# A two-layer post-norm decoder on one core: the last stage runs its experts over tiles listed by expert, and the second self attention turns its probabilities through two banks

### What does this kernel compute?

```python
attn = jnp.einsum('bhid,bhjd->bhij', q, k)
attn = attn + jnp.take_along_axis(qL, idx, axis=-1)                     # relative positions, query side
attn = attn + jnp.swapaxes(jnp.take_along_axis(kL, idx, axis=-1), 2, 3) # key side
attn = jax.nn.softmax(attn, axis=-1)
out = jnp.einsum('bhij,bhjd->bhid', attn, v)
S = jax.vmap(lambda a, seg: jax.ops.segment_sum(a, seg, num_segments=NUM_BUCKETS))(a_t, rp)
out = out + jnp.einsum('inbh,hnd->bhid', S, rpe_v_table)
```

```python
mla_out = ao @ o_w + o_b
probs = jax.nn.softmax(mla_out @ router_w + router_b, axis=-1)
topw, topi = jax.lax.top_k(probs, TOPK)                     # TOPK = 2 of E = 8
topw = topw / (topw.sum(-1, keepdims=True) + 1e-08)
combine = jnp.sum(jax.nn.one_hot(topi, E, dtype=probs.dtype) * topw[..., None], axis=-2)
h1 = jax.nn.gelu(jnp.einsum('bsd,edf->ebsf', mla_out, w1) + b1[:, None, None, :], approximate=False)   # f = 512
h2 = jnp.einsum('ebsf,efd->ebsd', h1, w2) + b2[:, None, None, :]
return hs + 0.3 * jnp.einsum('bse,ebsd->bsd', combine, h2)
```

### Which lines change?

In the second self attention the PSUM bank for turned probabilities becomes two, and the two shared banks become one. The order of TensorE, ScalarE and VectorE inside a tick is laid out anew for this. In the last stage each token's two experts are found per sequence, while the attention runs; the attention output is kept in DRAM once for each pair of token and expert, not turned. A matmul with a triangle of ones ranks the pairs, and GpSimd writes each pair's number into a table in DRAM that is ordered by expert. After the attention, 71 tiles of up to 128 pairs of one expert follow: the tile's rows are gathered by an indirect DMA, turned by TensorE, multiplied with w1 and w2 of the tile's expert (chosen by a register), and scattered by an indirect DMA to DRAM. A last pass over the 16 sequences loads two rows for each token, weights and adds them, and normalizes.

```diff
-        R, o, oT = sc.sb("outT", [P, 2, S]), sc.sb("o", [P, NT, D]), sc.sb("oT", [P, DC, S])
+        R, o, oT = sc.sb("outT", [P, 2, S]), sc.sb("o", [P, 2, NT, D]), sc.sb("oT", [P, DC, S])
...
-        turn, avb = sc.ps("turned"), sc.ps("outT_sums")
-        misc = [sc.ps(f"misc{i}") for i in range(2)]
+        turn, avb, misc = [sc.ps(f"turned{i}") for i in range(2)], sc.ps("outT_sums"), sc.ps("misc")
...
-        place = {u: (misc[i % 2], dealt[i - 2] if i >= 2 else None) for i, u in enumerate(dealt)}
+        place = {u: (misc, dealt[i - 1] if i >= 1 else None) for i, u in enumerate(dealt)}
...
             def turn_probs(m, a):
                 pe.wait_ge(s_exp, 4 * m + a + 1)
-                if 4 * m + a:
-                    pe.wait_ge(s_wT, 4 * m + a)
+                if 4 * m + a >= 2:
+                    pe.wait_ge(s_wT, 4 * m + a - 1)
                 for jt in range(NT):
                     for t in range(NT):
-                        ins = nc.tensor.transpose(turn[:, jt * S + t * P:jt * S + (t + 1) * P], E[:, 4 * (m % 2) + a, t, jt * P:(jt + 1) * P], ident[:, :])
+                        ins = nc.tensor.transpose(turn[a % 2][:, jt * S + t * P:jt * S + (t + 1) * P], E[:, 4 * (m % 2) + a, t, jt * P:(jt + 1) * P], ident[:, :])
                 ins.then_inc(s_tr, 1)
...
             for n in ticks:
                 todo = {kind: [u for u in uses(n) if u[0] == kind] for kind in ("oT", "back", "KX", "V", "proj", "xT", "QX", "srT")}
-                for kind in ("oT", "back"):
+                for use in todo["back"]:
+                    shared(use)
+                if quad(n - 1):
+                    turn_probs(n - 1, 0)
+                for use in todo["srT"][0:1]:
+                    shared(use)
+                if quad(n - 1):
+                    turn_probs(n - 1, 1)
+                if quad(n):
+                    scores(n)
+                for use in todo["srT"][1:2]:
+                    shared(use)
+                if quad(n):
+                    skewed_keys(n)
+                for use in todo["KX"]:
+                    shared(use)
+                if quad(n - 1):
+                    turn_probs(n - 1, 2)
+                    turn_probs(n - 1, 3)
+                if quad(n - 3):
+                    weighted(n - 3)
+                for kind in ("oT", "V", "proj", "xT"):
                     for use in todo[kind]:
                         shared(use)
-                if quad(n):
-                    scores(n)
-                if quad(n - 1):
-                    turn_probs(n - 1, 0)
-                for kind in ("KX", "V", "proj", "xT"):
-                    for use in todo[kind]:
-                        shared(use)
-                if quad(n - 1):
-                    turn_probs(n - 1, 1)
                 if quad(n + 4):
                     position_rows(n + 4)
-                if quad(n - 1):
-                    turn_probs(n - 1, 2)
                 for use in todo["QX"]:
                     shared(use)
-                if quad(n - 1):
-                    turn_probs(n - 1, 3)
-                for use in todo["srT"]:
-                    shared(use)
-                if quad(n - 3):
-                    weighted(n - 3)
...
             for n in ticks:
+                if quad(n - 1):
+                    copy_turned(n - 1, 0)
+                    copy_turned(n - 1, 1)
+                if quad(n):
+                    probs(n, 0)
+                    probs(n, 1)
+                if quad(n - 1):
+                    copy_turned(n - 1, 2)
+                    copy_turned(n - 1, 3)
+                if quad(n):
+                    probs(n, 2)
+                    probs(n, 3)
                 if (s := seq(n - 8)) is not None:
                     act.wait_ge(s_oT, s + 1)
                     if s >= 1:
                         act.wait_ge(s_proj, s)
-                    nc.scalar.copy(oT[:, :, :], place["oT", s, 0][0][:, :].rearrange("p (c k) -> p c k", c=DC)).then_inc(s_oTs, 1)
-                if quad(n):
-                    probs(n, 0)
-                    probs(n, 1)
...
-                    probs(n, 2)
-                    probs(n, 3)
+                    nc.scalar.copy(oT[:, :, :], misc[:, :].rearrange("p (c k) -> p c k", c=DC)).then_inc(s_oTs, 1)
...
+        NJ, TOK, OUTSIDE = 2 * NB * S // P + E - 1, NB * S, 1 << 20
+        TAB = (E - 1) * TOK + (NJ + 1) * P
+        tokens = nc.dram_tensor("ff1_pairs_by_expert", (TAB, 1), U32, kind="Internal").ap()
+        mla = nc.dram_tensor("ff1_mla_by_pair", (2 * TOK, D), F32, kind="Internal").ap()
+        ye = nc.dram_tensor("ff1_expert_out_by_pair", (2 * TOK, D), F32, kind="Internal").ap()
+        fill, pair = sc.sb("outside", [P, TAB // P], U32), sc.sb("pair", [P, NB * NT, 2], U32)
...
+        xg, yt, yk = A.QA[:, 0, 0:3, :], A.QA[:, 1, 0:3, :], A.KT[:, :, :, :].rearrange("p j (t k) d -> p j t k d", k=2)
+        xgT = A.QA[:, :, 3, :].rearrange("p j (c r) -> p j c r", c=DC)
+        acc, y = mN, xT
         L = Norms(nc, sc)
...
+                sp.wait_ge(A.freed, A.evicted("rows", s))
+                for k in range(2):
+                    sp.dma_start(mla[2 * S * s:2 * S * (s + 1), :].rearrange("(t p k) d -> k p t d", k=2, p=P)[k, :, :, :],
+                                 mN[:, s % 2, :, :]).then_inc(s_mo[s % 2], 16)
+            sp.wait_ge(A.freed, len(at))
+            sp.dma_start(b1[:, :, :], W["L1_ffn_b1"].unsqueeze(0).broadcast_to([P, E, F])).then_inc(s_w, 16)
+            for i in range(2):
+                sp.wait_ge(s_pair[i], 64 * (NB // 2))
+            sp.wait_ge(s_tab, 1)
+            for j in range(NJ):
+                if j >= 8:
+                    sp.wait_ge(s_ys[(j - 8) % 3], 16 * ((j - 8) // 3 + 1))
+                row = nc.sync.value_load(ri[0:1, j:j + 1], min_val=0, max_val=TAB - P)
+                sp.dma_start(idt[:, j % 8:j % 8 + 1], tokens[bass.ds(row, P), :]).then_inc(s_id[j % 8], 16)
...
-            sp.wait_ge(A.freed, len(at))
+                sp.wait_ge(s_ys[i], 16 * len(range(i, NJ, 3)))
...
+                    sp.dma_start(yk[:, s % 2, :, :, :].rearrange("p t k d -> p t (k d)"), ye[2 * S * s:2 * S * (s + 1), :].rearrange("(t p k) d -> p t (k d)", k=2, p=P)).then_inc(s_yk[s % 2], 16)
...
+            pool.wait_ge(s_filled, 16)
+
+            def list_pairs(s):
+                pool.wait_ge(s_pos, s + 1)
+                for t in range(NT):
+                    for k in range(2):
+                        nc.gpsimd.indirect_dma_start(tokens[:, :], bass.IndirectOffsetOnAxis(ap=pos[:, s % 2, t, k:k + 1], axis=0),
+                                                     pair[:, NT * s + t, k:k + 1], None).then_inc(s_pair[s % 2], 16)
...
+                if s >= 5:
+                    list_pairs(s - 5)
+            for s in range(NB - 5, NB):
+                list_pairs(s)
+            for i in range(2):
+                pool.wait_ge(s_mo[i], 32 * (NB // 2))
+            for i in range(-2, NJ + 4):
+                if i + 2 < NJ:
+                    j = i + 2
+                    pool.wait_ge(s_id[j % 8], 16 * (j // 8 + 1))
+                    if j >= 3:
+                        pool.wait_ge(s_xt, j - 2)
+                    nc.gpsimd.indirect_dma_start(xg[:, j % 3, :], None, mla[:, :], bass.IndirectOffsetOnAxis(ap=idt[:, j % 8:j % 8 + 1], axis=0),
+                                                 bounds_check=2 * TOK - 1, oob_is_err=False).then_inc(s_xg[j % 3], 16)
+                if i >= 4:
+                    j = i - 4
+                    pool.wait_ge(s_yt, j + 1)
+                    nc.gpsimd.indirect_dma_start(ye[:, :], bass.IndirectOffsetOnAxis(ap=idt[:, j % 8:j % 8 + 1], axis=0), yt[:, j % 3, :], None,
+                                                 bounds_check=2 * TOK - 1, oob_is_err=False).then_inc(s_ys[j % 3], 16)
...
+                elif kind == "rows":
+                    for t in range(NT):
+                        ins = nc.tensor.matmul(A.misc[:, t * D:(t + 1) * D], oT2[:, t * P:(t + 1) * P], ow[:, :], start=True, stop=True)
+                    ins.then_inc(A.filled, 1)
+                elif kind == "rank":
+                    pe.wait_ge(s_oh, s + 1)
+                    counts = cnt[:, :, :].rearrange("p t e -> p (t e)")
+                    nc.tensor.matmul(A.misc[:, 0:NT * E], tri[:, :], counts, start=True, stop=True)
+                    nc.tensor.matmul(A.misc[:, NT * E:2 * NT * E], ones[:, :], counts, start=True, stop=True).then_inc(A.filled, 1)
...
-                    m = u - 1
-                    pe.wait_ge(s_g, 4 * (m + 1))
-                    if m >= 3:
-                        pe.wait_ge(s_acc, added((m - 3) // E, (m - 3) % E))
-                    for t in range(NT):
-                        for f in range(FC):
-                            ins = nc.tensor.matmul(w2_bank[m % 3][:, t * D:(t + 1) * D], h1(m, f)[:, t * P:(t + 1) * P],
-                                                   w2[:, m % E, f, :], start=(f == 0), stop=(f == FC - 1))
```

(160 more changed lines are left out.)

318 lines of the change are left out of this document (143 added, 175 removed).

### Where does the old version spend its time?

How to read it: one execution, slowest core, us unless ns; L and a number is a source line. 1 busy time by engine, 2 the same in 40 slices (tenths; PEclk the granted TensorE clock), 3 DMA queues, 4 the chain that set the end, 5 groups by cost and what they waited for, 6 DMA issues and landing times. The chain is left out here.

```text
span 6305.4 us, 116778 instructions
## 1 busy us (share of the span) xinstructions
PE 5451.3 (86%) x40900; PEld 4228.7 (67%) x40900; DVE 2946.4 (47%) x12708; ACT 2994.6 (47%) x7018; POOL 1693.0 (27%) x2043
## 2 busy tenths in 40 slices
PE   5999999969959999568888876999995888999999
PEld 3677777755547777456776764766773445888887
DVE  3766666735623443234444434777774444211111
ACT  2777777735633333134544443777773445222222
POOL 2666666641214443311112110222222000000000
PEclk6999999979979999789999998999997999999999
DMA  0000000000121111157777762222222000000000
GB/s 25 5 8 8 8 8 8 5 24 27 35 57 31 33 38 31 41 127 168 169 170 169 171 145 79 88 90 85 87 86 94 15 18 21 17 15 11 16 16 6
DMA packets 620482, 355.10 MB, mean 56 GB/s; under 512 B 260911, under 2 KB 610303, under 8 KB 619904
## 3 DMA queue, kind: packets, MB, share of 16 engines
q1 hardware_dynamic: 619904, 347.63, 21.5%
HBM read 220.01 MB, written 127.50 MB: 55 GB/s over the span
## 5 line engine op out<-in xcount | busy, mean ns | idle before, releaser
L2917 ACT ACTIVATE ff_E<-ff_scores,ff_b1T 128x256 f32<-128x256 f32 x384 | 161.2, 471 | 646.1 <-PE ff_scores L2843 646.1
L2552 ACT ACTIVATE xa_E<-xa_E,xa_neg_max 128x256 f32<-128x256 f32 x1024 | 436.8, 501 | 61.2 <-DVE xa_neg_max L2625 61.2
L2143 ACT ACTIVATE sa_E<-sa_E,sa_top 128x256 f32<-128x256 f32 x512 | 218.1, 498 | 423.2 <-DVE sa_top L2214 423.2
L2621 DVE CUSTOM_DVE_ANT_0 xa_E<-xa_scores,xa_mask 128x256 f32<-128x256 f32 x1024 | 373.1, 420 | 82.9 <-PE xa_scores L2486 81.9
L663 ACT ACTIVATE sa_probs<-sa_scores,sa_minus_top 128x64 f32<-128x64 f32 x1536 | 386.3, 342 | 0.2
L2843 PE MATMUL ff_scores<-ff_mlaT,ff_w 128*128 128x256 f32 x1536 | 355.1, 381 | 3.2 <-DMA ff_mlaT<-ff_mla_turned 3.2
L2843 PEld LDWEIGHTS ff_scores<-ff_mlaT,ff_w 128*128 128x128 f32 x1536 | 293.7, 191 | 43.7 <-issue 3.2
L2474 PE MATMUL xa_turned<-xa_ident,xa_E 128*128 128x128 f32 x2048 | 293.1, 280 | 23.0 <-DVE xa_wT L2608 10.4
L2865 PE MATMUL ff_scoresT<-ff_w,ff_E 128*128 128x256 f32 x1376 | 312.0, 380 | 0.0
L461 POOL TENSOR_TENSOR sa_kept<-sa_probs,sa_chosen 128x512 f32<-128x512 f32 x192 | 244.4, 1273 | 211.5 <-ACT sa_probs L663 201.7
L763 DVE MATCH_REPLACE8 sa_chosen<-sa_top,sa_scores 128x64 f32<-128x64 f32 x1536 | 300.7, 208 | 0.3 <-issue 0.2
(11 more groups left out here) (499 smaller groups left out, 14118.0 us busy)
## 6 DMA issues: line engine op xcount, KB each, us to landing
xa_mask<-in_mask_Bx16xSxS_ff_dram SPq DMA_DIRECT2D x256, 256.0 KB, 3.0
rpe_q_rows<-sa_rows_out SPq DMA_DIRECT2D x64, 512.0 KB, 3.3
rpe_k_rows<-sa_rows_out SPq DMA_DIRECT2D x64, 512.0 KB, 5.1
sa_sums<-rpe_sums SPq DMA_DIRECT2D x64, 512.0 KB, 4.8
sa_bq<-rpe_q_rows SPq DMA_DIRECT2D x192, 94.0 KB, 4.2
sa_bk<-rpe_k_rows SPq DMA_DIRECT2D x192, 94.0 KB, 4.1
rpe_sums<-sa_E SPq DMA_DIRECT2D x384, 47.0 KB, 2.2
ff_x<-act SPq DMA_DIRECT2D x48, 256.0 KB, 3.1
```

The costliest lines, as they stand in the source:

```text
L2143: ins = nc.scalar.activation(E[:, 4 * (m % 2) + a, t, :], E[:, 4 * (m % 2) + a, t, :], ACT.Exp, bias=top[:, m % 2, a, t:t + 1])
L2552: ins = nc.scalar.activation(e, e, ACT.Exp, bias=ntop[:, n % 4, i, t:t + 1], scale=1.0)
L2621: nc.vector.tensor_tensor_reduce(out=E[:, n % 6, t, :], in0=s_bank[n % 3][:, t * S:(t + 1) * S], in1=mask[:, g % 4, i, t, :], scale=1.0, s ...
```

### What were the times without the change?

| what | before |
|---|---|
| median of 3 runs | 6308.42 us (6307.63 to 6320.32) |
| the profiled execution's own time | 6307.13 us |
| its span | 6305.4 us |
| TensorE busy (PE) | 5451.3 us, 86% |
| VectorE (DVE) / ScalarE (ACT) / GpSimd (POOL) busy | 2946.4 / 2994.6 / 1693.0 us |
| landing of a load of `ff_x`, 256 KB | 3.1 us |
| TensorE idle before turning `sa_E`, put down to the copy of `sa_wT` | 107.6 us |

### What was expected?

It took TensorE to bound the last stage: 505 us of new parts against 915 saves 410 us, and the self attention saves 95. 6308 - 410 - 95 gives 5803 us, said as 5800, range 5670 to 5930.

### What happened to the run time?

The edit saved 10.0% of the run time.

| what | before | after |
|---|---|---|
| median | 6311.77 us (6307.63 to 6320.32, 4 runs) | 5683.17 us (5676.56 to 5692.5, 4 runs) |
| ratio | | 0.9004, 95% interval 0.8984 to 0.9023 |
| the profiled execution's own time, its span | 6307.13, 6305.4 us | 5692.5, 5690.8 us |
| TensorE busy | 5451.3 us | 4883.2 us |
| VectorE / ScalarE / GpSimd busy | 2946.4 / 2994.6 / 1693.0 us | 2957.1 / 2929.3 / 1850.3 us |

A forecast was written before the change was run, and what follows sets the result against it.

The forecast's parts named there:

- The tile: Last stage, each of 71 tiles of 128 rows: 4.35 us of passes and transposes plus 0.65 us, 5.0 us, together 355 us.
- The sum of passes: In a tile: the columns of 16 TensorE matmul passes of 0.216 us each, 3.45 us.
- The six transposes: In a tile: about 0.9 us, as four of them took 0.6 us in the self attention.
- the 0.65 us on top: In a tile: an estimate for loading the expert's number into a register and for waits.
- The gathers are hidden: In the tiles: gathers are issued three tiles ahead and should be hidden; no time was added for them.
- The parts around the tiles: Last stage, all estimates: 30 us before the first tile, 90 us for the last pass, 30 us added in the attention.
- The last pass over the 16 sequences: End of the last stage: 5.5 us for each sequence, where 1 MB moves for each, so 90 us.
- The attention's additions: Last stage's attention: 2 us a sequence for the second output product and the ranks, 30 us.
- The part replaced: TensorE-bound part of the old last stage, from 5381 to about 6300 us, some 915 us.
- The self attention: Second self attention: 1.5 us saved of a 16.3 us tick over 64 ticks, 95 us.
- the second bank removes most of the waits on copies: Self attention: TensorE waits up to 0.8 us for a copy; the shared bank brings other waits; net 1.5 us a tick.
- The way to the other side: Tiles: gather, products and scatter don't overlap; 13 us a tile, self attention unchanged, about 6465 us; slower by over 0.2%: chance 0.02.

### Why was the prediction right, and where it was not?

The measured 5683 us lies 117 us under the forecast of 5800 us and just inside its range, whose lower end is 5670. The direction and the order of the two gains were right: some 500 us from the last stage and 120 us from the self attention, against 410 and 95. But one of the two came by another way than the prediction said, so that its 95 us were near by luck.

The main cause of the outcome is that each token's two experts run instead of all eight, in a stretch where TensorE sets the time before and after. With the self attention put back as it was and the last stage changed, the kernel took 5806.2 us against 6316.8 before: 511 of the 629 us. The expert part went from 933.5 us with TensorE busy 912 us to 294.4 us of tiles with TensorE busy in all of the 282 us looked at.

**The tile, said to take 5.0 us: 4.10 us in the steady stretch.** The sum of passes was right: 16 of 0.216 us, 3.45 us. The six transposes took 0.65 us rather than 0.9, and the 0.65 us on top, for loading the expert's number and for waits, was not there at all: the load takes 0.30 us for each tile and the register operations behind it 0.15 us, in the queue of TensorE's weight loads, and TensorE shows no idle time beside them. At 71 tiles of 5.0 us the prediction has 355 us where 294.4 were measured, 60 us too much, half of the whole miss.

**The gathers are hidden: yes, but with little room.** GpSimd spends 1.02 us on each indirect DMA and a gather lands 2.8 us (median) after its issue. With half of the second product left out, a tile went from 4.06 to 3.68 us only, where TensorE's work fell by 0.86 us, and it waited for gathers. The Trainium skill, *DMA: Bandwidth & Descriptors*, section "Anatomy of one DMA", gives for a DMA on the GpSimd path a fit of 2.0 us plus its bytes over 436e3; for the 128 KB of a gather that would be an estimate of 2.3 us. The trace has 2.1 us at the shortest and 2.8 us in the median, so it agrees roughly and the median is longer.

**The parts around the tiles.** Said to be 30 us before the first tile: 29.2. The last pass over the 16 sequences, said to be 90 us: 77.1, or 4.8 us a sequence; the chain that ended last goes through its loads of two rows for each token, which land in 3.8 to 4.9 us. The attention's additions (second output product, ranks), said to be 30 us: 18.6 us at equal granted clock (529.0 us with the last stage alone changed against 510.4 us before, both at 0.92), and 35 us in the profiled execution of the change, whose clock was 0.89 there.

**The part replaced, said to be 915 us: 933.5 us.** It was read from the first product with w2 at 5381 us; the first with w1 is at 5371.9, and the last sequence's sum and norm reach to 6305.4.

**The self attention: size near, reason wrong.** The prediction gave the gain to the second turned bank (the PSUM bank that TensorE turns the probability tiles into), with some of it lost to the single shared bank, 1.5 us of a 16.3 us tick (the work of four heads). It gave the new order of the work no term at all. The tick fell by 1.96 us, from 16.22 to 14.26. The failed step is "the second bank removes most of the waits on copies": it does remove the wait for copies out of the turned bank, 55 us in 600, but with the new banks in the old order TensorE waits in other places, mostly for the one shared bank, and idles 2.9 us a tick as before. That kernel was 39 us slower (5845.0 against 5806.2 us with the old banks), and by the traces this is not more waiting: TensorE was busy 0.6 us a tick longer, at a mean granted clock of 0.97 instead of 1.00. The new order with the old banks was as fast as the whole change (5682.3 against 5683.2 us).

The gain belongs to the order of the work in all three streams, with the second buffer of the output `o` that came with it and was not tried by itself. In the old order the weighting of the values stood right behind VectorE's copies of the position sums, which it needs, and the back product (which turns the weighted values back) right behind VectorE's product, 1.4 us of idle a tick. The copies out of the turned bank stood in ScalarE's stream behind 1.7 us of exponentials or 2.05 us of position rows, another 1.5 us. The new order brings TensorE's idle time from 2.95 to 1.14 us a tick at the same clock of 1.00. Parts of it bring less than their share: moving the sums and the weighting alone gave nothing (5809.1 us; the wait for turned tiles grew from 54.7 to 95.8 us in 600, and the mean clock fell to 0.97), everything else of the new order alone gave 33 us (5773.3 us), both 124 us. Which of those remaining moves matters most was not taken apart.

**The way to the other side** (a tile of 13 us, with gather, products and scatter one after the other) did not occur: a gather is issued while earlier tiles are computed, and TensorE waited for one at the first two tiles only.

### What carries over to other kernels?

When a stretch is bound by TensorE, count its passes at the duration the trace shows; register loads and transfers issued several steps ahead added nothing here. But test how far below the next bound lies, here only 10% of a tile. When TensorE idles in many short waits, look at what stands just ahead of each awaited instruction in the stream of the engine that must do it: reordering all streams together gave 124 us here, while a second buffer for the bank most waited for, taken from another pool, moved the waits elsewhere and cost 39 us. Two waits in the same loop can cover each other, so a move that gives nothing alone is no proof that it's worthless. And compare the granted clock of two kernels before you put their difference down to waits: in two of the kernels here it was 0.97 instead of 1.00, and TensorE was busy 0.3 and 0.6 us a tick longer.

### What did the runs show of the hardware?

A small scattered write landed late beside a large load. The last lists of pairs were issued between 5296.1 and 5300.8 us, each by 0.96 us of GpSimd's time, and landed 12.43 us after the last began, while the tiles' gathers and scatters landed in 2.1 to 4.4 us. The load of 2 MB of biases, issued at 5295.1 us, took 15.2 us in the same stretch (DMA share 0.58 there). In the six other kernels with this last stage the same write took 11.3 to 12.6 us and the load 14.8 to 16.1 us. That it was this load that held the write up was not tried.

TensorE's granted clock, 1.00 in the tiles (2.4 GHz), is 0.50 in the gap of 18 us before them (1.2 GHz), where TensorE does nothing, and 0.53 on the mean in the last pass, where it does next to nothing. The first product with w1 after the gap took 3.62 us for its four matmuls, at a clock of 0.50, a later one 1.88 us, so the first tile pays for the pause.

The clock can also fall inside a loop that keeps TensorE busy four fifths of the time. With the new banks in the old order it was at 0.50 for some 3 us about every 68 us, and with the sums moved alone four times in 190 us. With the old banks and the old order, at the same share of idle time (36 of 200 us against 34 and 33), it stayed at 1.00. The waits lay differently: the longest single one was 1.3 us there, 0.8 us with the new banks and 2.4 us with the sums moved. No length of a wait sets the three apart, and what does was not tried.
